# Seven products of a first layer on TensorE: four of them in three float32r passes instead of one float32 product, and three small edits beside it

## The chip, the cores and the metric

One core of a Trainium2 chip runs the whole program. The metric is the device time of one execution in microseconds (us).

## What is computed

A recommendation tower: 1024 samples, each with 39 rows of 16 numbers looked up in tables, three layers of compressed interaction, then a small network. Cut to what matters:

```python
e = jnp.stack([tbl_f[ids[:, f]] for f in range(39)], axis=1)   # 1024 x 39 x 16
x0 = xk = e
for W in (f0, f1, f2):                                         # each to 128 maps
    z = jnp.einsum('bfd,bgd->bfgd', x0, xk).reshape(b, f * g, d)
    xk = jnp.einsum('bpd,pm->bmd', z, W); outs.append(xk)
z = jnp.sum(jnp.concatenate(outs, axis=1), axis=-1)            # 1024 x 384
h = relu(concat([z, dense_ctx]) @ W_top1 + b_top1)             # 512
h = relu(h @ W_top2 + b_top2)                                  # 256
y = h @ W_top3                                                 # 1024 x 1
```

## The kernel before

**Tiling.** The batch is cut into 8 tiles of 128 samples, a tile into 4 chunks of 32, so there are 32 chunks; a chunk has 32 x 16 = 512 columns. "Place 0 to 3" below is a chunk's place in its tile. Work on a chunk g is laid out in 20 slots (`SLOTS`), two halves of 10; slot u of a half handles group k = u mod 10 of four fields (the last of three).

**First layer.** The products of field pairs are formed on 117 partitions (39 fields x 3 distances), in 7 sets: `pairs[:, i]` is loaded by SP (L287) and multiplied in place with `same` by VectorE (L687). TensorE multiplies each of the 7 sets with its weights `ws[:, i]` in float32 into the bank `ps_l1` (L388); this is called first-layer product i. For chunk g+1 they stand in slots 0, 2, 4, ..., 12 of chunk g (`L1_AT`), VectorE's multiplications for chunk g+2 in slots 6 to 18 (`MULT_AT`). The result goes to `x1h` (ScalarE, L567, float32r) and `x1l`, the rest (VectorE, L693).

**Second layer.** In every slot TensorE makes two products of 512 columns, each in three float32r passes (x1h by wh, x1h by wl, x1l by wh, L412), into a ring of 6 banks. Four of the ten groups (`ON_ACT` = 0, 2, 5, 7) are scaled by ScalarE into `prod` (L580), four places of 512 columns a half; the six others are scaled and summed by VectorE into `acc` (L718, L721). GpSimd adds the later three places of `prod` to the first as they come (L353, a "fold"), then halves the sum twice (L358, L362) and adds `acc` to give `x2t` (L370, slots 9 and 19). Between these GpSimd issues the gathers of table rows, one in every even slot (L332; in chunk 0 one in every slot, none from chunk 28 on).

**Third layer and network.** Each chunk's `x2t` is multiplied with `diag` (L421) and copied to `gram` by ScalarE (L602); the products of a tile with `w2` (L432) run in slots 15 to 27 of the next tile's 80, the network's three layers in slots 31 to 43, with the result in `ps_mlp`, copied to `y` and stored (L631, L633). The last tile's run at the end, after everything else (`last_tail`).

**What sets the order.** Every engine has its own instruction queue, written out by hand from these slot tables, and works it in order; semaphores join them. TensorE waits for a ring bank until VectorE or ScalarE has used it. SP's queue loads per chunk `same`, seven `pairs` (each after TensorE has used the last one), `x0t`; behind chunk 2's stands the load of `w2` in one piece (2.5 MB, L315), behind chunk 3's the network's weights (L323).

Of the kernel before, what the change touches and what calls it, by code (L numbers as in the profile page):

```python
# [83 lines left out]
def mults_at(g, u):  # L84
# [46 lines left out]
def build(nc, t_ids, t_first, t_table, t_ctx, t_wu, t_wl, t_w1, t_w2, t_top1, t_b1, t_top2, t_b2, t_top3,  # L131
          t_ident, t_mask, x0_dram, xt_dram, t_out):
    with ExitStack() as ctx:
# [35 lines left out]
        prod = sb("prod", [P, 2, 2, GF * NA * P])  # L169
# [108 lines left out]
        def _(sp):  # L278
            def load_rows(n, pairs_of):
# [31 lines left out]
            for n in range(1, ALL):  # L311
                load_rows(n, range(PAIRS))
                load_x0t(n)
                if n == 2:
                    sp.dma_start(w2[:, :, :], t_w2).then_inc(s_w2, LAND)  # L315
                if n == 3:
                    sp.wait_ge(s_zeros, 1)
                    for dst, src in ((top1[:, :, :],
                                      t_top1[0:3 * P, :].rearrange("(k p) n -> p k n", p=P)),
                                     (top1c[0:CTX, :], t_top1[3 * P:3 * P + CTX, :]),  # L320
                                     (top2[:, :, :], t_top2.rearrange("(k p) n -> p k n", p=P)),
                                     (top3[:, :], t_top3), (b1[:, :], t_b1), (b2[:, :], t_b2)):
# [494 lines left out]
```

## Time and profile before

| | us |
|---|---|
| median of 3 runs | 1320.64 (1319.94 to 1321.01) |
| the profiled execution | 1320.58 |
| its span, first to last instruction | 1318.8 |
| TensorE busy | 1267.8 |
| VectorE busy | 1034.0 |
| GpSimd busy | 990.5 |
| ScalarE busy | 753.4 |
| mean granted TensorE clock | 0.995 |

Durations below are of the one profiled execution. A timeline row gives the start from the span's begin, the duration, engine and line, what is written and read, shapes and count; a bracket at its end gives the engine's idle time before it and what ended that. TensorE's rows overlap: passes of 512 columns last 0.39 us each but start 0.23 us apart, so what one costs is read from starts. The clock is a share of 2.4 GHz: 1.00 is that, 0.50 is 1.2 GHz.

### The profile page before, as it was taken

The page shows a single profiled execution, that of the slowest core. Times are in us where ns is not written, and L with a number is a line of the kernel's source. Part 1 is how long each engine was busy: PE and PEld are TensorE (multiplying, and loading weights), DVE is VectorE, ACT ScalarE, POOL GpSimd, SP SyncE. Part 2 cuts the span into 40 slices and gives each one's busy share as a digit, 9 for nine tenths or more (in the row PEclk, how much of TensorE's full clock was granted, in tenths as well). Part 3 has the DMA queues.
Part 4 walks back from the last instruction along what each step waited for, and adds up shares of the span by engine and source line. Part 5 has one row for each costly group of instructions (what it writes and reads, how often), then busy time and mean ns, then how long its engine had stood idle before and what let it go on. Part 6 is the DMA issues. An engine that isn't in the chain of part 4 may idle for free.

```text
span 1318.8 us, 19719 instructions
## 1 busy us (share of the span) xinstructions
PE 1267.8 (96%) x5616; PEld 972.8 (74%) x5616; DVE 1034.0 (78%) x3248; ACT 753.4 (57%) x2572; POOL 990.5 (75%) x708
## 2 busy tenths in 40 slices
PE   2988999999999999999999999999999999999996
PEld 2666777777777777887778777787777777777785
DVE  3789898678886888778886788867888688877781
ACT  1554666566655666456665566655665566655672
POOL 7889888678885888768886788876888678754562
PEclk9999999999999999999999999999999999999999
DMA  5543222123222422224222242212322133221000
GB/s 180 128 139 91 63 65 68 47 51 67 63 62 51 57 62 63 56 55 63 64 60 55 48 63 68 64 46 56 63 64 61 56 46 70 62 57 45 1 1 1
DMA packets 180448, 81.90 MB, mean 62 GB/s; under 512 B 139642, under 2 KB 149242, under 8 KB 180212
## 3 DMA queue, kind: packets, MB, share of 16 engines
q1 hardware_dynamic: 101742, 70.80, 21.3%
q10 hardware_dynamic: 68358, 7.29, 3.9%
q0 software_dynamic: 10240, 2.58, 2.4%
q8 instruction: 44, 0.72, 0.2%
q14 instruction: 64, 0.52, 0.1%
HBM read 74.12 MB, written 6.49 MB: 61 GB/s over the span
## 4 chain that ended last, share of the span: by engine, by line
PE 85%; DVE 9%; issue 2%; POOL 1%; DMA 1%; ACT 1%; ACTq 1%; SPq 0%; POOLq 0%; DVEq 0%
PE ps_ring L412 57%; PE ps_l L388 14%; DVE acc L721 7%; PE ps_mlp L432 5%; PE ps_ring L421 4%; PE ps_mlp L448 2%; PE ps_mlp L457 1%; POOL emb L332 1%; DVE x1l L693 1%; PE ps_mlp L497 1%; DVE sum_next L698 1%; ACT prod L580 1%; DMA emb<-in_table,rows_of 0%; PE ps_mlp L514 0%; ACTq L545 0%
## 5 line engine op out<-in xcount | busy, mean ns | idle before, releaser
L721 DVE SCALAR_TENSOR_TENSOR acc<-ps_ring,x0t,acc 128x128 f32<-128x128 f32 x2816 | 769.6, 343 | 184.1 <-PE ps_ring L412 184.1
L580 ACT ACTIVATE prod<-ps_ring,x0t 128x128 f32<-128x128 f32 x2048 | 556.1, 383 | 473.0 <-PE ps_ring L412 472.7
L353 POOL TENSOR_TENSOR prod<-prod 128x1024 f32<-128x1024 f32 x192 | 460.2, 2397 | 223.7 <-ACT prod L580 221.8
L412 PE MATMUL ps_ring<-wh,x1h 128*128 128x512 f32 (+1 forms) x1280 | 598.0, 467 | 15.8 <-DVE acc L721 9.7
L412 PE MATMUL ps_ring<-wl,x1h 128*128 128x512 f32 (+1 forms) x1280 | 499.6, 390 | 0.0
L412 PE MATMUL ps_ring<-wh,x1l 128*128 128x512 f32 (+1 forms) x1280 | 498.4, 389 | 0.0
L332 POOL DMA_INDIRECT emb<-in_table,rows_of x320 | 330.6, 1033 | 66.6 <-issue 38.6
L412 PEld LDWEIGHTS ps_ring<-wh,x1h 128*128 128x128 f32 x1280 | 241.7, 189 | 106.7 <-issue 37.4
L412 PEld LDWEIGHTS ps_ring<-wl,x1h 128*128 128x128 f32 x1280 | 242.1, 189 | 76.8 <-issue 34.2
L412 PEld LDWEIGHTS ps_ring<-wh,x1l 128*128 128x128 f32 x1280 | 241.1, 188 | 52.1
L388 PE MATMUL ps_l<-pairs,ws 117*128 117x512 f32 x448 | 228.5, 593 | 0.0
L687 DVE TENSOR_TENSOR pairs<-pairs,same 117x512 f32<-117x512 f32 x224 | 207.6, 929 | 13.6 <-DMA pairs<-x_dram 13.6
L590 ACT ACTIVATE diag<-x0t,mask 128x160 f32<-128x160 f32 x256 | 116.6, 631 | 3.1 <-ACT y L631 3.1
L358 POOL TENSOR_TENSOR prod<-prod 128x512 f32<-128x512 f32 x64 | 100.4, 1569 | 5.0
L388 PEld LDWEIGHTS ps_l<-pairs,ws 117*128 117x128 f32 x448 | 85.0, 190 | 21.8 <-DVE pairs L687 2.1
L421 PE MATMUL ps_ring<-diag,x2t 128*128 128x320 f32 x256 | 89.6, 432 | 1.1 <-POOL x2t L370 1.1
L432 PEld LDWEIGHTS ps_mlp<-gram,w 128*128 128x128 f32 x546 | 74.9, 191 | 18.8 <-issue 13.5
L718 DVE TENSOR_SCALAR acc<-ps_ring,x0t 128x128 f32<-128x128 f32 x128 | 44.4, 348 | 43.3 <-PE ps_ring L412 42.5
L432 PE MATMUL ps_mlp<-gram,w 128*128 128x128 f32 x546 | 75.5, 274 | 0.0
L602 ACT COPY gram<-ps_ring 128x320 f32<-128x320 f32 x128 | 58.5, 457 | 18.9 <-PE ps_ring L421 15.6
L421 PEld LDWEIGHTS ps_ring<-diag,x2t 128*128 128x128 f32 x256 | 47.9, 189 | 27.7 <-issue 18.5
L362 POOL TENSOR_TENSOR prod<-prod 128x256 f32<-128x256 f32 x64 | 49.1, 766 | 5.0
(42 smaller groups left out, 314.5 us busy)
## 6 DMA issues: line engine op xcount, KB each, us to landing
pairs<-x_dram SPq DMA_DIRECT2D x221, 234.0 KB
same<-x_dram SPq DMA_DIRECT2D x32, 234.0 KB
emb<-in_table,rows_of POOLq DMA_INDIRECT x320
xt_dram<-spread ACTq DMA_DIRECT2D x32, 80.0 KB
x0t<-xt_dram SPq DMA_DIRECT2D x32, 80.0 KB, 3.1
gram<-in_w SPq DMA_DIRECT2D x3, 832.0 KB, 7.7
w<-in_w SPq DMA_DIRECT2D x1, 2496.0 KB, 11.0
x_dram<-emb ACTq DMA_DIRECT2D x32, 72.0 KB, 2.7
```

The source lines that it names most:

```text
L332: pool.indirect_dma_start(emb[0:m, n % AHEAD, k, :], None, t_table, bass.IndirectOffsetOnAxis(ap=rows_of[0:m, n, k:k + 1].bitcast(U32), ax ...
L353: nc.gpsimd.tensor_tensor(part[:, :, 0:wide], part[:, :, 0:wide], part[:, :, a * wide:(a + 1) * wide], ALU.add).then_inc(s_fold, 1)
L358: nc.gpsimd.tensor_tensor(part[:, :, 0:2 * P], part[:, :, 0:2 * P], part[:, :, 2 * P:4 * P], ALU.add).then_inc(s_fold, 1)
L388: nc.tensor.matmul(ps_l1[:, :], ws[:, i, :], pairs[:, i, :], start=(i == 0), stop=(i == PAIRS - 1)).then_inc(s_l1, 1)
L412: mm = nc.tensor.matmul(out, x[:, g % 2, P * s:P * s + P], w[:, cols], start=(m == 0), stop=(m == 2))
L421: nc.tensor.matmul(ring("gram", g, s)[:, 0:FC * UB], x2t[:, g % 2, s, :], diag[:, g % 2, s, :, :].rearrange("p f b -> p (f b)"), start=Tru ...
L432: mm = nc.tensor.matmul(ps_mlp[:, 0:P], w2[:, f, :], gram[:, column(f), :], start=(f == 0), stop=(f == FIELDS - 1))
L580: ins = nc.scalar.mul(prod[:, q % 2, i, P * at:P * at + P], ring("y", j, i)[:, P * n:P * n + P], x0t[:, g % 3, f % 4, 2 * h + i, f // 4:f ...
L590: ins = nc.scalar.mul(diag[:, g % 2, :, :, b].rearrange("p s (j k) -> p j s k", j=4), x0t[:, g % 3, :, :, :], mask[:, b:b + 1])
L602: nc.scalar.copy(gram[:, :, at:at + UB], ring("gram", g, s)[:, 0:FC * UB].rearrange("p (f b) -> p f b", b=UB)).then_inc(s_gram, 1)
L687: nc.vector.tensor_tensor(pairs[:, i, :], pairs[:, i, :], same[:, n % 2, :], ALU.mult).then_inc(s_z1, 1)
L721: nc.vector.scalar_tensor_tensor(to, src, x0, to, ALU.mult, ALU.add).then_inc(s_acc, 1)
```

## The change

From chunk 2 on, the first-layer products 1, 3, 5 and 6 (`SPLIT`) are no longer one float32 product each. ScalarE casts the set to float32r (`zh`, in slots 17 of the chunk before, 1, 5 and 7), the rest `zl` = `pairs` - `zh` is formed by VectorE for the first and third of the four (slots 0 and 8) and by GpSimd for the second and fourth (slots 4 and 10), and TensorE makes three float32r passes. `zh` and `zl` have three buffers. The weights of these four sets are split once, in slots 12 and 13 of chunk 0. Besides: `w2` is loaded in 13 pieces and the network's weights in 9 transfers, one or two behind each `pairs` load of chunks 3, 4 and 5; the three later places of `prod` become two places `later` that are used in turn, and ScalarE waits for the fold that frees one; the last tile's result is computed as a row of 128 and stored from one partition.

```diff
+SPLIT = (1, 3, 5, 6)
+SPLIT_FROM = 2
+SPLIT_HIGH_AT = (17, 1, 5, 7)
+SPLIT_LOW_AT = (20, 4, 8, 10)
+LOW_ON_DVE = (0, 2)
+SPLIT_W_AT = 12
+Z_BUFS = 3
+LATER = 2
...
+def splits_at(g, u, at):
+    made = []
+    for v, slot in enumerate(at):
+        n = g + 1 if v else g + (2 if slot < SLOTS else 1)
+        if slot % SLOTS == u and SPLIT_FROM <= n < ALL:
+            made.append((n, v))
+    return made
...
-        prod = sb("prod", [P, 2, 2, GF * NA * P])
+        prod = sb("prod", [P, 2, 2, GF * P])
+        later = sb("later", [P, LATER, 2, GF * P])
...
+        def later_at(q, a):
+            return ((NA - 1) * q + a - 1) % LATER
...
                     sp.dma_start(pairs[:, i, :], pair_of(n, i)).then_inc(s_pair[i], LAND)
+                    if n in W2_WITH and PAIRS * (n - W2_WITH[0]) + i < W2_PARTS:
+                        w2_part(PAIRS * (n - W2_WITH[0]) + i)
+                    if n == TOP_WITH:
+                        top_part(i)
...
-                if n == 2:
-                    sp.dma_start(w2[:, :, :], t_w2).then_inc(s_w2, LAND)
...
-                        nc.gpsimd.tensor_tensor(part[:, :, 0:wide], part[:, :, 0:wide],
-                                                part[:, :, a * wide:(a + 1) * wide], ALU.add
+                        nc.gpsimd.tensor_tensor(part, part, later[:, later_at(q, a), :, :], ALU.add
                                                 ).then_inc(s_fold, 1)
...
+            def take_z_low(n, v):
+                pool.wait_ge(s_zh, split_turn(n, v) + 1)
+                b = split_buf(n, v)
+                nc.gpsimd.tensor_tensor(zl[:, b, :], pairs[:, SPLIT[v], :],
+                                        zh[:, b, :].bitcast(F32), ALU.subtract
+                                        ).then_inc(s_zl_pool, 1)
...
                     gathers_at(g, u)
                     fold(*place(SLOTS * g + u))
+                    for n, v in splits_at(g, u, SPLIT_LOW_AT):
+                        if v not in LOW_ON_DVE:
+                            take_z_low(n, v)
...
+                if n >= SPLIT_FROM and i in SPLIT:
+                    v = SPLIT.index(i)
+                    if n == SPLIT_FROM and v == 0:
+                        pe.wait_ge(s_wsl, 1)
+                    pe.wait_ge(*low_made(n, v))
+                    b = split_buf(n, v)
+                    for m, (w, z) in enumerate(((wsh, zh), (wsl, zh), (wsh, zl))):
+                        mm = nc.tensor.matmul(ps_l1[:, :], w[:, v, :], z[:, b, :],
+                                              start=(first and m == 0), stop=(last and m == 2))
+                    mm.then_inc(s_l1, 1)
...
-                last_layer(t)
+                pe.wait_ge(s_h2, t)
+                for n in range(HID2 // P):
+                    mm = nc.tensor.matmul(ps_mlp[0:1, 0:P], top3[:, n:n + 1], h2[:, n, :],
+                                          start=(n == 0), stop=(n == HID2 // P - 1))
+                mm.then_inc(s_y_ps, 1)
...
+            def take_z_high(n, v):
+                act.wait_ge(s_z1, PAIRS * n + SPLIT[v] + 1)
+                e = split_turn(n, v) - Z_BUFS
+                if e >= 0:
+                    act.wait_ge(s_l1, PAIRS * (SPLIT_FROM + e // len(SPLIT))
+                                + SPLIT[e % len(SPLIT)] + 1)
+                nc.scalar.copy(zh[:, split_buf(n, v), :], pairs[:, SPLIT[v], :]
+                               ).then_inc(s_zh, 1)
...
+                if a > 0 and (NA - 1) * q + a - 1 >= LATER:
+                    act.wait_ge(s_fold, folded((NA - 1) * q + a - 1 - LATER))
...
+            def split_w():
+                dve.wait_ge(s_wsh, 1)
+                for v, i in enumerate(SPLIT):
+                    ins = nc.vector.tensor_tensor(wsl[:, v, :], ws[:, i, :],
+                                                  wsh[:, v, :].bitcast(F32), ALU.subtract)
+                ins.then_inc(s_wsl, 1)
```

GpSimd's queue around the end of a chunk's first half, before: halvings (L358, L362), a gather (L332), x2t (L370), two gathers, the next half's first fold (L353).

```order
L358 TENSOR_TENSOR prod<-prod 128x2x256
L362 TENSOR_TENSOR prod<-prod 128x2x128
L332 DMA emb<-in_table,rows_of 128x16
L370 TENSOR_TENSOR x2t<-prod,acc 128x256
L332 DMA emb<-in_table,rows_of 128x16 x2
L353 TENSOR_TENSOR prod<-prod 128x2x512
```

The same place of GpSimd's queue in the changed kernel:

```order
L421 TENSOR_TENSOR prod<-prod 128x2x256
L425 TENSOR_TENSOR prod<-prod 128x2x128
L397 DMA emb<-in_table,rows_of 128x16
L433 TENSOR_TENSOR x2t<-prod,acc 128x256
L397 DMA emb<-in_table,rows_of 128x16
L439 TENSOR_TENSOR zl<-pairs,zh 117x512
L397 DMA emb<-in_table,rows_of 128x16
L417 TENSOR_TENSOR prod<-prod,later 128x1024
```

The subtraction of the fourth split product has come between the two gathers behind x2t.

TensorE's queue in slot 12, from the end of the slot's second product to the next slot's first, before (L388 is first-layer product 6):

```order
L412 MATMUL ps_ring5<-wh,x1h 128x512 [waits s_prod]
L412 MATMUL ps_ring5<-wl,x1h 128x512
L412 MATMUL ps_ring5<-wh,x1l 128x512
L388 MATMUL ps_l1<-pairs,ws 128x512 [waits s_z1]
L412 MATMUL ps_ring0<-wh,x1h 128x512 [waits s_prod]
```

The same place in the changed kernel:

```order
L497 MATMUL ps_ring5<-wh,x1h 128x512 [waits s_prod]
L497 MATMUL ps_ring5<-wl,x1h 128x512
L497 MATMUL ps_ring5<-wh,x1l 128x512
L468 MATMUL ps_l1<-zh,wsh 128x512 [waits s_zl_pool]
L468 MATMUL ps_l1<-zh,wsl 128x512
L468 MATMUL ps_l1<-zl,wsh 128x512
L497 MATMUL ps_ring0<-wh,x1h 128x512 [waits s_prod]
```

Product 6 waits for GpSimd's semaphore now, not for VectorE's multiplication alone.

VectorE's queue around slots 6 to 10 (L687 a multiplication, L721 the scaled sums of the groups), before:

```order
L721 SCALAR_TENSOR_TENSOR acc<-ps_ring,x0t,acc 128x128 x30
L687 TENSOR_TENSOR pairs<-pairs,same 117x512
L721 SCALAR_TENSOR_TENSOR acc<-ps_ring,x0t,acc 128x128 x8
L687 TENSOR_TENSOR pairs<-pairs,same 117x512
L721 SCALAR_TENSOR_TENSOR acc<-ps_ring,x0t,acc 128x128 x6
```

The same place in the changed kernel:

```order
L851 SCALAR_TENSOR_TENSOR acc<-ps_ring,x0t,acc 128x128 x30
L803 TENSOR_TENSOR pairs<-pairs,same 117x512
L851 SCALAR_TENSOR_TENSOR acc<-ps_ring,x0t,acc 128x128 x8
L828 TENSOR_TENSOR zl<-pairs,zh 117x512
L803 TENSOR_TENSOR pairs<-pairs,same 117x512
L851 SCALAR_TENSOR_TENSOR acc<-ps_ring,x0t,acc 128x128 x6
```

The subtraction of the third split product stands ahead of slot 8's multiplication and of group 9, whose sum x2t waits for.

## Rows read from the trace of the kernel before

**Rows 1.** Page part 1: each engine's busy us, share of span, instructions.
```profile
PE 1267.8 (96%) x5616; PEld 972.8 (74%) x5616; DVE 1034.0 (78%) x3248; ACT 753.4 (57%) x2572; POOL 990.5 (75%) x708
```

**Rows 2.** Timeline of TensorE: start us, us, engine, line, operation, tiles, shapes, count.
```profile
602.86 1.02 PE L388 MATMUL ps_l<-pairs,ws 117*128 117x512 f32 x2
...
603.95 0.39 PE L412 MATMUL ps_ring<-wl,x1h 128*128 128x512 f32 x1
604.18 0.39 PE L412 MATMUL ps_ring<-wh,x1l 128*128 128x512 f32 x1
```

**Rows 3.** Timeline of GpSimd in chunk 23; in brackets idle time, releaser.
```profile
953.12 2.39 POOL L353 TENSOR_TENSOR prod<-prod 128x1024 f32<-128x1024 f32 x1
...
957.77 2.39 POOL L353 TENSOR_TENSOR prod<-prod 128x1024 f32<-128x1024 f32 x1 [1.15 <-ACT prod L580]
...
964.03 1.62 POOL L358 TENSOR_TENSOR prod<-prod 128x512 f32<-128x512 f32 x1
965.73 0.73 POOL L362 TENSOR_TENSOR prod<-prod 128x256 f32<-128x256 f32 x1
...
967.86 0.74 POOL L370 TENSOR_TENSOR x2t<-prod,acc 128x256 f32<-128x256 f32 x1
968.77 0.96 POOL L332 DMA_INDIRECT emb<-in_table,rows_of  x1 [0.16 <-issue]
```

**Rows 4.** Timeline of TensorE in chunk 23, first-layer product 6.
```profile
969.12 1.02 PE L388 MATMUL ps_l<-pairs,ws 117*128 117x512 f32 x2
```

**Rows 5.** Timelines of GpSimd and TensorE, chunks 24, 25, 26 (places 0, 1, 2).
```profile
1005.70 0.96 POOL L332 DMA_INDIRECT emb<-in_table,rows_of  x1 [0.16 <-issue]
...
1006.20 1.02 PE L388 MATMUL ps_l<-pairs,ws 117*128 117x512 f32 x2
...
1048.18 0.96 POOL L332 DMA_INDIRECT emb<-in_table,rows_of  x1 [0.15 <-issue]
...
1050.23 1.02 PE L388 MATMUL ps_l<-pairs,ws 117*128 117x512 f32 x2
...
1090.24 0.96 POOL L332 DMA_INDIRECT emb<-in_table,rows_of  x1 [0.16 <-issue]
...
1090.57 1.02 PE L388 MATMUL ps_l<-pairs,ws 117*128 117x512 f32 x2
```

**Rows 6.** Timeline of VectorE in chunk 23, a multiplication of slot 10.
```profile
965.99 1.02 DVE L687 TENSOR_TENSOR pairs<-pairs,same 117x512 f32<-117x512 f32 x1
```

**Rows 7.** One line each: count, duration ns min/median/max, first and last start, forms.
```profile
L567 ACT CAST x1h<-ps_l x32: 585/587/635, 36.2 to 1249.5; 128x512 fp32r<-128x512 f32 x32
...
L687 DVE TENSOR_TENSOR pairs<-pairs,same x224: 673/692/3079, 29.1 to 1222.7; 117x512 f32<-117x512 f32 x112
...
L358 POOL TENSOR_TENSOR prod<-prod x64: 1268/1623/1707, 62.8 to 1290.8; 128x512 f32<-128x512 f32 x64
```

**Rows 8.** Timelines of GpSimd and TensorE in chunk 1, x2t and product 6.
```profile
108.78 0.75 POOL L370 TENSOR_TENSOR x2t<-prod,acc 128x256 f32<-128x256 f32 x1
...
105.02 1.02 PE L388 MATMUL ps_l<-pairs,ws 117*128 117x512 f32 x2
```

**Rows 9.** Timeline of TensorE: its three longest idle times after 40 us.
```profile
76.98 0.77 PE L412 MATMUL ps_ring<-wh,x1h 128*128 128x512 f32 x1 [4.54 <-ACT prod L580]
...
102.81 0.50 PE L412 MATMUL ps_ring<-wh,x1h 128*128 128x512 f32 x1 [1.70 <-DVE acc L721]
...
117.93 0.79 PE L412 MATMUL ps_ring<-wh,x1h 128*128 128x512 f32 x1 [3.09 <-DVE acc L721]
```

**Rows 10.** Windows: bounds, us, busy (x) PE PEld DVE ACT POOL; PEclk, DMA, GB/s.
```profile
76.90:80.30 3.40, 3.32 (x7) 2.48 (x8) 3.40 (x14) 2.49 (x10) 3.07 (x3) 0.50 0.38 43
102.80:106.20 3.40, 3.39 (x13) 2.47 (x14) 3.40 (x6) 1.68 (x7) 3.32 (x2) 1.00 0.02 2
```

**Rows 11.** DMA to landing, us: of y's issues, of small reads.
```profile
DMA to landing us min/median/max: 7.1/8.0/10.0
...
ctxt<-in_ctxt ACTq DMA_DIRECT2D x8, 8.0 KB, 1.5
```

More of the change, by code:

```diff
@@ L30 @@
 W1_PARTS = 3
+W2_PARTS = 13
+W2_WITH = (3, 4)
+TOP_WITH = 5
 WARM_UP = 16
@@ L209, in build @@
         s_z1 = sem("s_z1")
+        s_zh = sem("s_zh")
+        s_zl_dve = sem("s_zl_dve")
+        s_zl_pool = sem("s_zl_pool")
+        s_wsh = sem("s_wsh")
+        s_wsl = sem("s_wsl")
         s_l1 = sem("s_l1")
@@ L247, in gathered, with split_turn, split_buf, low_made @@
             return s_emb[n % AHEAD], LAND * GATHERS * (n // AHEAD + 1)
+        def split_turn(n, v):
+            return len(SPLIT) * (n - SPLIT_FROM) + v
+        def split_buf(n, v):
+            return split_turn(n, v) % Z_BUFS
+        def low_made(n, v):
+            mine = [w for w in range(len(SPLIT)) if (w in LOW_ON_DVE) == (v in LOW_ON_DVE)]
+            count = len(mine) * (n - SPLIT_FROM) + mine.index(v) + 1
+            return (s_zl_dve if v in LOW_ON_DVE else s_zl_pool), count
+        def later_at(q, a):
+            return ((NA - 1) * q + a - 1) % LATER
+        def folded(v):
+            return (NA + 1) * (v // (NA - 1)) + v % (NA - 1) + 1
         def pair_of(n, i):
@@ L278, in _, with w2_part, top_part @@
         def _(sp):
+            def w2_part(v):
+                fs = slice(FIELDS // W2_PARTS * v, FIELDS // W2_PARTS * (v + 1))
+                sp.dma_start(w2[:, fs, :], t_w2[:, fs, :]).then_inc(s_w2, LAND)
+            def top_part(v):
+                if v == 0:
+                    sp.wait_ge(s_zeros, 1)
+                if v < 3:
+                    pieces = ((top1[:, v, :], t_top1[P * v:P * v + P, :]),)
+                elif v < 5:
+                    k = slice(2 * (v - 3), 2 * (v - 3) + 2)
+                    pieces = ((top2[:, k, :],
+                               t_top2.rearrange("(k p) n -> p k n", p=P)[:, k, :]),)
+                elif v == 5:
+                    pieces = ((top1c[0:CTX, :], t_top1[3 * P:3 * P + CTX, :]), (top3[:, :], t_top3))
+                else:
+                    pieces = ((b1[:, :], t_b1), (b2[:, :], t_b2))
+                for dst, src in pieces:
+                    sp.dma_start(dst, src).then_inc(s_top, LAND)
             def load_rows(n, pairs_of):
@@ L386, in front @@
                     wait(pe, s_sums, n)
-                pe.wait_ge(s_z1, PAIRS * n + i + 1)
-                nc.tensor.matmul(ps_l1[:, :], ws[:, i, :], pairs[:, i, :],
-                                 start=(i == 0), stop=(i == PAIRS - 1)).then_inc(s_l1, 1)
+                first, last = i == 0, i == PAIRS - 1
+                if n >= SPLIT_FROM and i in SPLIT:
[8 more added lines that the diff above has]
+                    mm.then_inc(s_l1, 1)
+                else:
+                    pe.wait_ge(s_z1, PAIRS * n + i + 1)
+                    nc.tensor.matmul(ps_l1[:, :], ws[:, i, :], pairs[:, i, :],
+                                     start=first, stop=last).then_inc(s_l1, 1)
             def emptied(*what):
@@ L574, in products @@
                     act.wait_ge(*x0t_there(g))
+                a = ON_ACT.index(k)
+                if a > 0 and (NA - 1) * q + a - 1 >= LATER:
+                    act.wait_ge(s_fold, folded((NA - 1) * q + a - 1 - LATER))
+                to = later[:, later_at(q, a), :, :] if a else prod[:, q % 2, :, :]
                 for i in range(2):
@@ L656, in _ @@
                         products(j)
+                    for n, v in splits_at(g, u, SPLIT_HIGH_AT):
+                        take_z_high(n, v)
+                    if g == 0 and u == SPLIT_W_AT:
+                        split_w()
                     if g == 0 and u == SECOND_STORE_AT:
@@ L755, in _ @@
                         products(j)
+                    if g == 0 and u == SPLIT_W_AT + 1:
+                        split_w()
+                    for n, v in splits_at(g, u, SPLIT_LOW_AT):
+                        if v in LOW_ON_DVE:
+                            take_z_low(n, v)
                     for n, i in mults_at(g, u):
```

46 lines of the change are left out of this document (29 added, 17 removed).

## The prediction

> **What bounds the kernel now.** I read the page's busy shares first: TensorE is busy 96% of the span, VectorE 78%, GpSimd 75%, ScalarE 57% [rows 1]. Next comes TensorE's own timeline, because only its idle time or its own work can shorten the span. From chunk 2 on it runs the rows of [rows 2] almost without a gap; its three larger gaps all lie early, at 77, 103 and 118 us [rows 9]. So a product that gets cheaper on TensorE is worth its full price, provided that its operand is there when TensorE arrives. The third view is therefore GpSimd's timeline beside TensorE's in one steady chunk [rows 3, 4], since the change makes TensorE wait for GpSimd at two places. The sum is made against the profiled execution, 1320.6 us (span 1318.8 and 1.8 around it), which is also the median of the runs.
>
> **Three passes for one float32 product: a gain on TensorE.** In [rows 2] the product of L388 starts at 602.86, the pass after next at 603.95: 1.09 us for it and one float32r pass. A float32r pass follows the last one 0.23 us later (603.95 to 604.18), so the product costs 0.86 us and its three passes 0.70: 0.16 us saved. 30 chunks x 4 products are changed; the 29 chunks layered from chunk 2 on count here, 116 x 0.16 = **-18.6 us**. Chunk 1 is costed below.
>
> **What the passes need.** Each split product needs zh (a ScalarE cast of 512 columns) and zl (a subtraction of 117x512 with two operands in SBUF; products 0 and 2 on VectorE, 1 and 3 on GpSimd). ScalarE's nearest row is L567 with 0.59 us [rows 7]; 4 x 0.59 = 2.4 us in a chunk of 39 us (the mean distance of TensorE's starts in [rows 4, 5]), on an engine that is 43% idle: nothing. VectorE's nearest is L687, same shape, same kinds of operands: 0.69 us median, 3.08 at most [rows 7]; its average load carries 2 of them. GpSimd's nearest is L358, also 512 elements: 1.27 to 1.71 us, median 1.62 [rows 7]. By load alone GpSimd has room too: 2 x 1.5 us more in 39. But where do they stand in its queue?
>
> **The wait that the change adds.** GpSimd works in order. In chunk 23 [rows 3] it waits at 957.77 for ScalarE's products of slot 5, and from there to the end of x2t at 968.60 every instruction follows the last one: fold, gather, fold, two halvings, gather, x2t. Then comes one gather, to 969.73. The new subtraction of split product 3 stands right behind that gather. TensorE, in the old kernel, starts first-layer product 6, the one that will need it, at 969.12 [rows 4], 0.61 us before GpSimd could even begin. So TensorE waits each chunk, and this is no wait that is paid once: the chain starts again from TensorE's own slot 5, 13.6 us ahead of product 6, and a TensorE that is held at slot 12 hands slot 5 of the next chunk over just as late.
> The price: the 0.61, plus 0.32 because TensorE saves 0.16 twice between slots 5 and 12 and arrives earlier, plus 1.28 for the subtraction undisturbed, plus 0.1 for the semaphore: 2.3 us. I read the same two rows for one chunk at each place in a tile [rows 5]. Place 2: gather ends 1091.20, TensorE starts 1090.57, so 0.63 and again 2.3. Place 0: 1006.66 against 1006.20, 0.46 and 2.2. Place 1, where the third layer's products lengthen TensorE's way: 1049.14 against 1050.23, 1.09 in hand, 0.6.
> To this come meetings of GpSimd and VectorE at SBUF. The row shows one: a VectorE multiplication that needs 0.69 takes 1.02 at 965.99 [rows 6], since it ends only after GpSimd's halving of 965.73 has ended at 966.46, and the other way round L358 takes 1.62 at 964.03 [rows 3] where 1.27 would do [rows 7]. The change puts another such VectorE operation just there (slot 8), so the next multiplication slides between GpSimd's two halvings and holds up the second one. I take 0.5 us a chunk for it; at place 1, where x2t follows VectorE closely, 0.8. At place 3 the subtraction of split product 1 (1.3 to 1.6 us) also stands before the fold of 957.77, whose idle time is 1.15: 0.3 more.
> (The Trainium skill, "SBUF — State Buffer", section "SBUF: two separate sides", says that the port pair that VectorE and GpSimd share is locked for a whole instruction and the later one is fully blocked. It speaks against this change, which adds such instructions on both engines. By it a meeting costs up to a whole instruction of the other; without it the sum would be 1351.)
> Sum of the waits: place 3, 7 chunks x 3.1; place 2, 7 x 2.8; place 0, 6 x 2.65; place 1, 6 x 1.4; in the last three split chunks there are no more gathers ahead of it and I take 0.6 together: **+66 us**. Without any meetings they are 7 x 2.4 + 7 x 2.3 + 6 x 2.2 + 6 x 0.6 + 0.2 = 50.
> The wait for split product 1 (slot 6) lies inside the same stretch, after slot 5, and isn't added again; so do VectorE's subtractions for 0 and 2, if late.
>
> **Chunk 1.** Here GpSimd is late: it has gone from one instruction to the next since its first gather, and ends x2t of this half at 109.53, while TensorE starts product 6 at 105.02 [rows 8]. The two new subtractions (2 x 1.45), the gather between and some meeting put product 3's operand at about 114.0, 9 us after TensorE was there. TensorE stands idle meanwhile; so VectorE catches up, and the gap of 3.09 at 117.93 with the 3.4 us at half clock behind it (1.7 lost) [rows 9, 10] should go: 9.0 - 4.8 = **+4.2 us**, all from chunk 1.
>
> **Weights in pieces.** At 77 us TensorE waits 4.54 us for ScalarE [rows 9], whose queue stood behind the transfers while w2 (2.5 MB) was landing, and 3.4 us at half clock follow [rows 10]. Pieces should end that, 6.2 us. But the time is bought for a TensorE that then waits for GpSimd until 114 anyway: **0**. Were GpSimd not in the way, it would be -6.2. The added splitting of ws (four casts of 128 columns, four subtractions) lies in chunk 0 and is covered by the same wait.
>
> **Two places for later products.** ScalarE now waits, before group 2, 5 or 7, for the fold two groups back. The fold of slot 2's products starts at 953.12 and ends at 955.51, before TensorE is through with slot 5, whose products GpSimd awaits at 957.77 [rows 3]; its place is wanted again only for slot 7. 0, and behind it in the ScalarE queue nothing moves. The folds read one piece less spread out; 2.39 us is kept.
>
> **The last result as a row.** The old transfer of y writes 128 separate values and lands after 7.1 us at least [rows 11], and nothing else is under way. One row of 512 bytes lies between a small read, 1.5 us [rows 11], and what it costs now. Its single piece is like the read's few, so I take 2.4, nearer to that: 7.1 - 2.4 less 0.2 for a wider copy, **-4.5 us** (from -5.4 to 0.2).
>
> **Sum:** 1320.6 - 18.6 + 66 + 4.2 - 4.5 = 1367.7, so **1368 us**, 3.6% slower. Without meetings at the port 1351; with every one a whole instruction longer, about 1385.
>
> **Rivals.**
> A, faster: the wait for zl isn't there, because GpSimd's chain from slot 5 turns out to be elastic. It decides at 2.3 us: once GpSimd reaches the subtraction 2.3 us sooner after slot 5, the waits vanish and 1320.6 - 18.6 + 4.2 - 4.5 = 1302 remains (1295 if chunk 1 profits of the pieces too). For it: on average GpSimd has room, 25% idle [rows 1]. Against it: in [rows 3] none of that idle time lies between 957.77 and 969.73, and the distance repeats from tile to tile within 0.1 us. 0.12, and 0.02 that part of it brings the time within 0.2% of before.
> B, slower still: the waits bring the clock down. After idle gaps of 4.54 and 3.09 us the clock stood at 0.50 for 3.4 us; after one of 1.70 it stayed at 1.00 [rows 9, 10]. The new gaps are 2 to 3 us, between these. A drop costs 1.7 us; in 20 chunks that is 34: 1402. Half of them 1385. For it: 3.09 was enough once. Against it: ring banks that VectorE frees late will split a wait in two pieces, each below 1.7 to 2. 0.17 for 1385 or more.
> (The Trainium skill, "TensorE: Matmul & The Clock Gate", section "A second HAM failure mode: psum-queue depth-cycling", tells of short idles between groups that let the clock swing at every turn; by it this rival is the result. The trace bears it out at 3.09 us and not at 1.70.)
> C: the change does less than it says, split products not on TensorE's path but VectorE becomes the bound (each meeting 3 us as in L687's longest row). 26 x 3 on top of the passes: within the range of B; 0.03, counted there.
>
> **Numbers.** The forecast, 1345 to 1385: 0.62. B and C: 0.2. A: 0.12. Between A and the forecast, waits of 20 to 40 us in all, 1320 to 1345: 0.06. For 8 in 10 the range takes the forecast, the nearer half of B and the upper part of the piece in between: 1335 to 1400. A difference of 0.2% is about what can be told from no change. Slower 0.84, same 0.03, faster 0.13.
>
> **What would show it.** Right: TensorE idle before the first pass of split product 3, released by GpSimd's zl, 2 to 3 us in about 20 chunks and under 1.5 at place 1; three passes 0.70 us long; each tile of four chunks some 7.4 us longer (10.0 of waits less 16 x 0.16); the last transfer landing in under 3 us; no idle of 4.5 us at 77. Wrong: GpSimd's subtraction ending before TensorE arrives in steady chunks, or many stretches at clock 0.5 after 140 us.

## The result, and the profile after

1381.0 us (1380.7 to 1382.7) against 1320.3 (1319.9 to 1321.0) for the kernel before on the same chip: ratio 1.0464, 95% interval 1.0448 to 1.0481. The change makes the kernel 4.6% slower; 1368 was forecast, range 1335 to 1400.

The first two parts of the page after, which answer to [rows 1]: TensorE lost 4 points of its share, the other three each gained 2 to 4.

```profile
PE 1273.9 (92%) x5736; PEld 989.7 (72%) x5736; DVE 1124.9 (82%) x3312; ACT 816.6 (59%) x2696; POOL 1088.4 (79%) x768
...
PE 55%; POOL 24%; DVE 12%; issue 6%; ACT 2%; ACTq 0%; DMA 0%; POOLq 0%; SPq 0%
```

The second line is the chain of work that ended last: a quarter of it is GpSimd's. The list of waits says where they meet (engine, tile, line, then the releaser; us in total, times, longest):

```profile
PE ps_l L468 <- POOL zl L439: 51.2, 37, 8.7
PE ps_ring L497 <- DVE acc L851: 14.8, 37, 0.9
ACT later L687 <- POOL prod L417: 5.4, 2, 3.2
```

L468 is the line of a split product's three passes, L439 GpSimd's subtraction. TensorE's timeline in chunk 23, from slot 2 to the product of slot 12, answers to [rows 2] and [rows 4]:

```profile
1004.35 0.40 PE L468 MATMUL ps_l<-zh,wsh 117*128 117x512 f32 x1
1004.59 0.40 PE L468 MATMUL ps_l<-zh,wsl 117*128 117x512 f32 x1
1004.82 0.39 PE L468 MATMUL ps_l<-zl,wsh 117*128 117x512 f32 x1
1005.05 0.40 PE L497 MATMUL ps_ring<-wh,x1h 128*128 128x512 f32 x1
...
1012.34 0.50 PE L468 MATMUL ps_l<-zh,wsh 117*128 117x512 f32 x1 [0.68 <-POOL zl L439]
...
1022.34 0.51 PE L497 MATMUL ps_ring<-wh,x1h 128*128 128x512 f32 x1 [0.43 <-DVE acc L851]
...
1026.33 0.50 PE L468 MATMUL ps_l<-zh,wsh 117*128 117x512 f32 x1 [1.62 <-POOL zl L439]
```

Where nothing waits the three passes take 1004.35 to 1005.05, 0.70 us. Slot 6's product waits 0.68, the ring in slot 11 0.43, slot 12's product 1.62. A wait in brackets is shorter than the shift it makes: from the pass before, 1024.31, to 1026.33 are 2.02 us where 0.23 would do, so 1.79.

GpSimd in the same chunk, the queue of [rows 3]:

```profile
1011.01 1.28 POOL L439 TENSOR_TENSOR zl<-pairs,zh 117x512 fp32r<-117x512 f32 x1
1012.24 2.41 POOL L417 TENSOR_TENSOR prod<-prod,later 128x1024 f32<-128x1024 f32 x1
1014.81 1.23 POOL L397 DMA_INDIRECT emb<-in_table,rows_of  x1 [0.16 <-POOL prod L417]
1016.35 2.39 POOL L417 TENSOR_TENSOR prod<-prod,later 128x1024 f32<-128x1024 f32 x1 [0.31 <-ACT later L687]
1018.82 1.62 POOL L421 TENSOR_TENSOR prod<-prod 128x512 f32<-128x512 f32 x1
1020.52 1.07 POOL L425 TENSOR_TENSOR prod<-prod 128x256 f32<-128x256 f32 x1
1021.75 0.95 POOL L397 DMA_INDIRECT emb<-in_table,rows_of  x1 [0.16 <-issue]
1022.72 1.16 POOL L433 TENSOR_TENSOR x2t<-prod,acc 128x256 f32<-128x256 f32 x1
1024.03 0.96 POOL L397 DMA_INDIRECT emb<-in_table,rows_of  x1
1025.01 1.27 POOL L439 TENSOR_TENSOR zl<-pairs,zh 117x512 fp32r<-117x512 f32 x1
```

and VectorE beside it, which answers to [rows 6]:

```profile
1018.51 0.78 DVE L828 TENSOR_TENSOR zl<-pairs,zh 117x512 fp32r<-117x512 f32 x1
1019.21 1.78 DVE L803 TENSOR_TENSOR pairs<-pairs,same 117x512 f32<-117x512 f32 x1
1020.92 1.63 DVE L851 SCALAR_TENSOR_TENSOR acc<-ps_ring,x0t,acc 128x128 f32<-128x128 f32 x6
```

From 1012.24 on GpSimd runs, with one pause of 0.31 us, until the subtraction of slot 10 ends at 1026.28, and TensorE goes on 0.05 us later. Three things in these rows are larger than before: the second halving 1.07 (0.73), x2t 1.16 (0.74), and VectorE's multiplication of slot 8, 1.78 us (0.69). It ends at 1020.99, after GpSimd's first halving has ended (1020.44); the second halving, in its turn, ends 0.60 us after that. The pause of 0.31 at 1016.35 is new in kind: GpSimd there waits for ScalarE, whose products come late since TensorE was held in slot 6. TensorE is held there at place 3 and in chunk 2 only; at the other places it doesn't wait in slot 6.

**Where the 60.5 us of span went** (1318.8 to 1379.3), read from the start of each chunk's first ring product in both traces. Up to chunk 2: +6.5. Chunks 2 to 27: +59.5. Chunks 28 to 31: +0.5. The end: -6.0. In the steady part a chunk at place 3 is longer by 3.20 us, at place 2 by 2.49 (chunk 2 by 3.08), at place 0 by 1.77, at place 1 by 1.13 (2.42 and 1.95 in two of the six). With the 0.64 that four cheaper products give back, the waits are 3.84, 3.13, 2.41 and 1.77 us.

### The profile page after: what moved, and what is told of

Its sections match the earlier page's. It is cut to its first block, busy times and chain, and to the rows that moved or that the text cites. A ratio compares the mean times of both kernels' runs of the same rounds, so it can differ in the third digit from the quotient of the medians.

```text
span 1379.3 us, 20530 instructions
## 1 busy us (share of the span) xinstructions
PE 1273.9 (92%) x5736; PEld 989.7 (72%) x5736; DVE 1124.9 (82%) x3312; ACT 816.6 (59%) x2696; POOL 1088.4 (79%) x768
## 4 chain that ended last, share of the span: by engine, by line
PE 55%; POOL 24%; DVE 12%; issue 6%; ACT 2%; ACTq 0%; DMA 0%; POOLq 0%; SPq 0%
PE ps_ring L497 37%; POOL emb L397 11%; DVE acc L851 7%; POOL prod L417 6%; PE ps_l L468 5%; PE ps_mlp L517 4%; POOL zl L439 3%; DVE pairs L803 3%; POOL x2t L433 3%; PE ps_l L473 3%; PE ps_ring L506 3%; PE ps_mlp L533 1%; ACT later L687 1%; POOL prod L421 1%; PE ps_mlp L542 1%
## 5 line engine op out<-in xcount | busy, mean ns | idle before, releaser
L687 ACT ACTIVATE later<-ps_ring,x0t 128x128 f32<-128x128 f32 x1536 | 416.8, 382 | 338.6 <-PE ps_ring L497 330.9
L417 POOL TENSOR_TENSOR prod<-prod,later 128x1024 f32<-128x1024 f32 x192 | 461.0, 2401 | 186.9 <-ACT later L687 184.3
L497 PE MATMUL ps_ring<-wh,x1h 128*128 128x512 f32 (+1 forms) x1280 | 574.8, 449 | 21.5 <-DVE acc L851 14.8
L803 DVE TENSOR_TENSOR pairs<-pairs,same 117x512 f32<-117x512 f32 x224 | 242.2, 1083 | 13.2 <-DMA pairs<-x_dram 13.1
L687 ACT ACTIVATE prod<-ps_ring,x0t 128x128 f32<-128x128 f32 x512 | 139.0, 383 | 117.5 <-PE ps_ring L497 117.5
L473 PE MATMUL ps_l<-pairs,ws 117*128 117x512 f32 x208 | 106.3, 596 | 0.0
L468 PE MATMUL ps_l<-zh,wsh 117*128 117x512 f32 x120 | 52.8, 440 | 51.9 <-POOL zl L439 51.2
L665 ACT CAST zh<-pairs 117x512 fp32r<-117x512 f32 x120 | 80.2, 669 | 0.0
L439 POOL TENSOR_TENSOR zl<-pairs,zh 117x512 fp32r<-117x512 f32 x60 | 77.1, 1285 | 1.0
L468 PEld LDWEIGHTS ps_l<-zh,wsh 117*128 117x128 f32 x120 | 22.6, 188 | 75.6 <-POOL zl L439 67.5
```

Source lines behind the costliest of these rows:

```text
L417: nc.gpsimd.tensor_tensor(part, part, later[:, later_at(q, a), :, :], ALU.add).then_inc(s_fold, 1)
L439: nc.gpsimd.tensor_tensor(zl[:, b, :], pairs[:, SPLIT[v], :], zh[:, b, :].bitcast(F32), ALU.subtract).then_inc(s_zl_pool, 1)
L468: mm = nc.tensor.matmul(ps_l1[:, :], w[:, v, :], z[:, b, :], start=(first and m == 0), stop=(last and m == 2))
L473: nc.tensor.matmul(ps_l1[:, :], ws[:, i, :], pairs[:, i, :], start=first, stop=last).then_inc(s_l1, 1)
L497: mm = nc.tensor.matmul(out, x[:, g % 2, P * s:P * s + P], w[:, cols], start=(m == 0), stop=(m == 2))
L687: ins = nc.scalar.mul(to[:, i, P * n:P * n + P], ring("y", j, i)[:, P * n:P * n + P], x0t[:, g % 3, f % 4, 2 * h + i, f // 4:f // 4 + 1])
```

## The experiments

My theory: TensorE waits for GpSimd's subtraction because it ends a chain without slack; the added load is the smaller part. Rivals: load and meetings at SBUF make it dear wherever it stands (load), or other parts of the change cost as much. The runs were spread over three chips, on which the medians of the kernel before were 1319.8 (runs 1 to 4), 1320.5 (5 to 8) and 1319.4 (9 to 12).

**1. GpSimd's subtractions left out.** The third pass of the second and fourth split product reads zh instead of zl, which leaves part of the result out.

```diff
-                        if v not in LOW_ON_DVE:
-                            take_z_low(n, v)
...
+                    third = zl if v in LOW_ON_DVE else zh
+                    for m, (w, z) in enumerate(((wsh, zh), (wsl, zh), (wsh, third))):
```

> GpSimd's two subtractions per chunk are left out; TensorE still makes three passes for all four products, the third pass of products 3 and 6 reading zh once more instead of zl (so the output lacks those low parts). Theory P (TensorE waits because GpSimd's subtraction stands too late in its queue): the waits at slots 6 and 12 vanish, 1303 us (1295 to 1312). Theory M (three passes are no cheaper than the float32 product): 1315 or more even without waits, since only the last transfer's 6 us are left as a gain. Theory L (it is the added load and the meetings at the SBUF port that cost) says the same as P here.

Measured 1328.7 us (1326.6 to 1331.9), ratio 1.0076 (1.0054 to 1.0098). So GpSimd's subtractions cost 52 us, but without them the kernel isn't at the 1303 that I expected. The rows say what is next, chunk 23, VectorE and then TensorE in slot 11:

```profile
976.83 1.12 DVE L822 TENSOR_TENSOR zl<-pairs,zh 117x512 fp32r<-117x512 f32 x1
977.88 1.78 DVE L797 TENSOR_TENSOR pairs<-pairs,same 117x512 f32<-117x512 f32 x1
979.58 1.63 DVE L845 SCALAR_TENSOR_TENSOR acc<-ps_ring,x0t,acc 128x128 f32<-128x128 f32 x6
...
981.00 0.51 PE L491 MATMUL ps_ring<-wh,x1h 128*128 128x512 f32 x1 [0.78 <-DVE acc L845]
```

VectorE is behind by its own subtraction (1.12) and by a multiplication of 1.78 instead of 0.69, and its sums free the ring bank late.

**2. The same subtractions made, but TensorE doesn't wait for them** (ScalarE and SP do, before they overwrite what is read; the third pass reads zh).

```diff
-                    pe.wait_ge(*low_made(n, v))
+                    if v in LOW_ON_DVE:
+                        pe.wait_ge(*low_made(n, v))
+                    else:
+                        pe.wait_ge(s_zh, split_turn(n, v) + 1)
```

> GpSimd makes the same two subtractions at the same places, but TensorE doesn't wait for them (its third pass reads zh again for products 3 and 6, so the output lacks those low parts); the buffers' reuse waits for them instead. Theory P: within 8 us of the kernel without the subtractions, 1303 to 1312, because GpSimd has room on average and only TensorE's wait cost. Theory L: the load and the meetings are still there, so the time stays over 1350.

1334.5 us (1333.5 to 1335.5). 46.5 of the 52 us are TensorE's wait, 6 are GpSimd's load and its meetings. The time is not at 1303 to 1312, for the reason of the first run, but it is within 8 us of that run and far from the 1350 of the rival of load: the theory holds against it.

**3. The fourth subtraction in slot 7 instead of 10**, ahead of x2t and its gathers, and its cast in slot 5 instead of 7.

```diff
-SPLIT_HIGH_AT = (17, 1, 5, 7)
-SPLIT_LOW_AT = (20, 4, 8, 10)
+SPLIT_HIGH_AT = (17, 1, 5, 5)
+SPLIT_LOW_AT = (20, 4, 8, 7)
```

> Everything as in the changed kernel, but the fourth split product's subtraction stands in slot 7 of GpSimd's queue (ahead of a gather, x2t and another gather) instead of slot 10, and its cast in slot 5. Theory P: it ends some 2.1 us earlier after slot 5, so the last wait of a chunk goes from 1.6 us (idle) to nearly nothing, what is left is the wait for product 3 and part of the ring waits: 1335 (1325 to 1348). Theory L: no change, 1381.

1344.1 us (1343.4 to 1345.1): 37 us come back by moving one subtraction with its cast, and the waits for GpSimd's zl fall from 51.2 us to 9.5, while those for VectorE's sums rise from 14.8 to 21.4:

```profile
PE ps_ring L497 <- DVE acc L851: 21.4, 42, 3.7
PE ps_l L468 <- POOL zl L439: 9.5, 9, 3.9
```

**4 and 5. No split at all; then the four splits without any subtraction.** The first keeps the rest of the change. In the second the third pass always reads zh.

```diff
-SPLIT_FROM = 2
+SPLIT_FROM = ALL
```

> No product is split; the pieces of the weights, the two places for later products and the last row stay. By the prediction's terms 1320.3 - 5.9 for the end (as measured in the changed kernel) = 1314 if the pieces bring nothing, 1308 if the stop of 4.5 us at 77 us and the half clock behind it go. If the wait for a place in later takes over the stop, it stays at 1314.

1315.7 us (1313.3 to 1319.4, 10 runs), ratio 0.9975 (0.9959 to 0.9991).

> All four subtractions a chunk are left out, VectorE's too; the casts stay and the third pass of every split product reads zh again (the output lacks the low parts). Without GpSimd's two alone the time was 1328.7, not 1303, and TensorE waited 0.8 and 0.3 us a chunk for ring banks that VectorE frees. Theory V (VectorE's subtraction in slot 8, and the multiplication that it pushes into GpSimd's halvings, hold those banks up): the waits go and the passes' full 0.16 x 116 shows against the kernel without splits, 1315.7 - 18.6 = 1297 (1293 to 1302). Theory S (ScalarE's four casts hold the banks up, or a pass on 117 rows is dearer than 0.23): 1310 or more.

1303.4 us (1301.7 to 1304.6), ratio 0.9869 (0.9851 to 0.9887), between the two ranges that I had set. These two make a ledger. The passes bring 1315.7 - 1303.4 = 12.3 us, not 18.6. VectorE's two subtractions a chunk cost 1328.7 - 1303.4 = 25.3, GpSimd's load 5.8, TensorE's wait for it 46.5: together 65.3, from 1315.7 to 1381.0. The ledger holds for this order of adding the parts; in another order a part may count for more or less. The traces bear out the 25.3: 24.0 of it stand in TensorE's slots 10 and 11, where VectorE frees a ring bank late.

Why 12.3: against the run without splits a chunk at place 1 or 0 is shorter by 0.60 and 0.44, at place 2 or 3 by 0.35 only. The rows of slots 17 to 19 in chunk 22 of the fifth run, ScalarE and TensorE:

```profile
935.92 0.67 ACT L662 CAST zh<-pairs 117x512 fp32r<-117x512 f32 x1
...
936.43 0.49 ACT L706 COPY gram<-ps_ring 128x320 f32<-128x320 f32 x1
...
936.97 0.19 PEld L494 LDWEIGHTS ps_ring<-wh,x1h 128*128 128x128 f32 x1 [0.31 <-ACT gram L706]
```

ScalarE's copy of the third layer's product frees a ring bank, and the cast of split product 0 stands ahead of it. TensorE's slot 19 is 0.26 us longer there than without splits, for an instruction on the engine that is idlest of all. Over the chunks slot 19 gives back 5.1 us of what the passes save.

**6 and 7. Subtractions earlier, where nothing waits for their chain** (three splits, then two; one subtraction in slot 14 of the chunk before, one in slot 4; in the sixth product 1's on VectorE in slot 0).

```diff
-SPLIT = (1, 3, 5, 6)
-SPLIT_FROM = 2
-SPLIT_HIGH_AT = (17, 1, 5, 7)
-SPLIT_LOW_AT = (20, 4, 8, 10)
-LOW_ON_DVE = (0, 2)
+SPLIT = (1, 3, 6)
+SPLIT_FROM = 3
+SPLIT_HIGH_AT = (-8, -7, 1)
+SPLIT_LOW_AT = (0, -6, 4)
+LOW_ON_DVE = (0,)
...
-        n = g + 1 if v else g + (2 if slot < SLOTS else 1)
+        n = g + (1 if slot >= 0 else 2)
```

A negative slot is one of the chunk before: -6 is its slot 14. The seventh run has `(3, 6)`, `(-7, 1)`, `(-6, 4)` and no subtraction on VectorE.

> Three products split (1, 3, 6), from chunk 3 on, nothing left out. Product 1's subtraction on VectorE in slot 0, product 3's on GpSimd in slot 14 of the chunk before, product 6's on GpSimd in slot 4, each where GpSimd stood idle for 1.1 us or more in the profile before; none in slot 8 of VectorE. Theory P with V (place in the queue decides): 84 x 0.16 = 13 us below the kernel without splits: 1302 (1299 to 1309). Theory L (load and port meetings): above 1315.

> Only products 3 and 6 split, from chunk 3 on, both subtractions on GpSimd in slots 14 (chunk before) and 4, nothing left out. P with V: 56 x 0.16 = 9 us below the kernel without splits, 1307 (1304 to 1311). Theory L: 1315 or more.

Both missed: 1345.8 us (1345.3 to 1347.4) and 1344.6 (1343.8 to 1346.9). TensorE never waits for a zl there; the largest new wait of the seventh is for VectorE's sums:

```profile
PE ps_ring L497 <- DVE acc L851: 40.6, 46, 3.6
```

GpSimd and VectorE where chunk 23 of that run begins:

```profile
965.44 2.40 POOL L417 TENSOR_TENSOR prod<-prod,later 128x1024 f32<-128x1024 f32 x1
...
965.23 3.18 DVE L803 TENSOR_TENSOR pairs<-pairs,same 117x512 f32<-117x512 f32 x1
968.32 2.15 DVE L851 SCALAR_TENSOR_TENSOR acc<-ps_ring,x0t,acc 128x128 f32<-128x128 f32 x8
...
970.27 0.50 PE L497 MATMUL ps_ring<-wh,x1h 128*128 128x512 f32 x1 [0.89 <-DVE acc L851]
```

A multiplication of 0.69 takes 3.18: it ends only after GpSimd's whole fold, 965.44 to 967.84, though its own row starts 0.21 us before the fold's. The subtraction of slot 14 has moved GpSimd's folds so that they meet VectorE's multiplications of slots 12 to 18. A free stretch of GpSimd's queue is not a free place if VectorE's two-operand instructions stand beside it.

**8. No split, six places in `later` instead of two.**

> No product split, six places for later products instead of two, so that ScalarE waits for none. The stop of 2.5 us at 76 us in the kernel without splits ends with ScalarE waiting for a fold. If the two places cost that: 1.2 us less idle and, if the clock then holds, 1.7 more: 1313 (1310 to 1315). If they cost nothing: 1315.7.

1309.6 us (1308.0 to 1317.5, 7 runs), ratio 0.9943 (0.9914 to 0.9973), 6 us under the fourth run. Two of its seven runs took 1316.1 and 1317.5, as long as the fourth run's. From chunk 5 on the chunks of the two are equal to the hundredth nearly everywhere; the difference arises in chunks 0 and 1 (8.5 us in the traces, and 1.6 ahead of chunk 0; chunks 2 to 4 give back 2.9). The fourth run's TensorE has gaps of 2.49 and 1.47 us there that end with ScalarE's `later`, and one of 3.10 at 117.6; the eighth's longest is 1.33. With two places ScalarE waits there for GpSimd, which is late in the first chunks, and TensorE waits for ScalarE. In the changed kernel these rows stand where the stop of 4.54 us was [rows 9]:

```profile
75.10 2.17 ACT L687 ACTIVATE later<-ps_ring,x0t 128x128 f32<-128x128 f32 x8 [3.21 <-POOL prod L417]
...
76.39 0.47 PE L497 MATMUL ps_ring<-wh,x1h 128*128 128x512 f32 x1 [3.57 <-ACT later L687]
```

**9 and 10. Subtractions where VectorE has no multiplication (slots 1 to 5) or on VectorE in slot 0**, six places, from chunk 3 on: products 1 and 6, then 1, 3 and 6.

```diff
+SPLIT = (1, 6)
+SPLIT_FROM = 3
+SPLIT_HIGH_AT = (-3, 1)
+SPLIT_LOW_AT = (0, 4)
+LOW_ON_DVE = (0,)
+LATER = 6
```

The tenth has `(1, 3, 6)`, `(-3, -3, 1)` and `(0, 1, 4)`; -3 is slot 17 of the chunk before.

> Six places for later products; only first-layer products 1 and 6 in three passes, from chunk 3 on. Product 1's subtraction stands on VectorE in slot 0, product 6's on GpSimd in slot 4; VectorE has no two-operand multiplication in slots 1 to 5, so no meeting at SBUF. By my reading of the last two runs (what costs is where GpSimd's subtraction meets VectorE's multiplications, and that it ends a chain somebody waits for) nothing waits here, and 58 cheaper products x 0.16 us come off the 1309.6 us of the unsplit kernel with six places: 1300.5 (1297 to 1306). The rival, that VectorE or GpSimd is too full for any added subtraction wherever it stands: 1310 or more.

> As the run before, with product 3 split as well and its subtraction on GpSimd in slot 1, also in the stretch without VectorE's multiplications. By placing: 87 x 0.16 = 13.9 us off 1309.6, so 1296 (1293 to 1305); a little may be given back, since GpSimd's fold of slot 2's products then starts up to 1.3 us later in a chain with 1.15 us of idle time. By the rival (too little room on GpSimd): 1310 or more.

1310.1 us (1309.1 to 1310.4), ratio 0.9932 (0.9914 to 0.995), and 1319.8 (1318.2 to 1320.6). By the numbers that I set, both fall to the rival; the rows show that it isn't load. In neither is there a wait of TensorE for a zl in the steady part, nor a much longer one for VectorE's sums (10.4 and 13.6 us in all, 10.0 in the eighth). The tenth waits 9.2 us for `gram` instead, in 21 pieces. The ninth run's chunks are shorter than the eighth's by 0.29 at place 1 and 0.13 at place 0, as two cheaper products should make them at place 1 (0.32), but by 0.03 and 0.01 at places 2 and 3. The tenth's timeline at the end of chunk 22, ScalarE and TensorE:

```profile
948.01 1.18 ACT L665 CAST zh<-pairs 117x512 fp32r<-117x512 f32 x2
...
949.04 0.48 ACT L709 COPY gram<-ps_ring 128x320 f32<-128x320 f32 x1
949.58 0.44 PE L497 MATMUL ps_ring<-wh,x1h 128*128 128x384 f32 x1 [0.52 <-ACT gram L709]
```

Two casts stand ahead of the copy now, and the step of TensorE in slot 19 that takes 0.53 us in the eighth run and 0.69 in the ninth takes 1.20. So by the rows it is ScalarE's casts in slot 17 that eat the gain: slot 19 costs the ninth 3.8 us in all, and the tenth 10.0 more (some 0.5 at places 1, 2 and 3). Against that stand 4.4 that the third split product saves; with 0.9 elsewhere the tenth run is 6.5 us longer than the ninth from chunk 3 to the last. What the ninth still gained in its steady part, 4.3 us from chunk 4 on, it had lost in chunk 2, which is 6.0 us longer: GpSimd is still late there, one subtraction more delays its folds, and TensorE waits 1.95 us with 3.4 us at half clock behind it. Casts behind the gram copy, and splits from chunk 4 on, were not tried; my estimate from these rows (56 products x 0.16 off 1309.6) is some 9 us, to about 1301.

**11. The changed kernel with six places.**

> The changed kernel with six places for later products in place of two, nothing else. In the unsplit kernel two places cost 6 us, all at 74 us. Here GpSimd's late chain of chunk 1 sets TensorE's course until 115 us anyway, so this time should be hidden: 1381 to 1378. If ScalarE's waits for a place in later are part of what holds the steady chunks too, 5 us or more come off: under 1376.

1383.2 us (1382.1 to 1384.3). Nothing comes back: what two places cost alone is hidden behind GpSimd's late chain of chunk 1. TensorE goes on behind that chain at 116.0 us here and at 115.6 in the changed kernel, although its gaps ahead of it are others.

**12. The eighth run's kernel with `w2` and the network's weights in single transfers.**

> Unsplit kernel with six places for later products, but w2 in one transfer behind chunk 2's loads and the network's weights in six behind chunk 3's, as in the kernel before. If the pieces are what ends the 4.5 us stop at 77 us and the half clock behind it: 1309.6 + 6.2 = 1316 (1312 to 1318). If the pieces bring nothing: 1309.6 (1308 to 1311).

1315.6 us (1314.0 to 1316.9, 10 runs), 6.0 over the eighth. As much as expected, but its profile doesn't show the expected stop: TensorE's gap at 77 us is 1.57 there, and another one has come at 50 us, behind a multiplication of VectorE that took 3.36 us. That meeting made chunk 0 late, so `w2`'s single transfer was issued at 72.76, between the two stores in ScalarE's queue (72.37 and 72.84) instead of ahead of both (67.22 and 70.40 in the kernel before), and the stores took 0.44 and 1.36. So the medians fit the 6 us, but this profile shows another early loss of about that size, and the cause isn't settled. What the traces do show is the stores' own time, in the kernel before with `w2` in one piece just ahead of them, and in the changed kernel:

```profile
70.40 4.12 ACTq L545 DMA_DIRECT2D x_dram<-emb  x2
```

```profile
69.62 1.06 ACTq L634 DMA_DIRECT2D x_dram<-emb  x2
```

The best kernel that computes the whole result is the eighth, 1309.6 us, with the ninth equal to it.

## Why the prediction was right, and where it was not

**The wait: right.** GpSimd's chain of [rows 3] has no slack behind slot 5, the subtraction ends 14.04 us after that slot's fold begins, and TensorE waits each chunk. The second and third run show that it is this wait (46.5 us) and this place (37 us). Rival A's condition, an elastic chain, is refuted.

**Its size: 10.5 us short.** For chunks 2 to 27 the forecast's terms come to 49.0 (65.6 of waits less 26 x 0.64), the traces to 59.5. By place 3.84, 3.13, 2.41, 1.77 against 3.1, 2.8, 2.65, 1.4. Two steps of the prediction failed.

The larger one is ScalarE's casts, "on an engine that is 43% idle: nothing". The cast for split product 0 stands in slot 17 ahead of a copy of `gram` that frees a ring bank, and TensorE waits for that bank in slot 19. At the end of chunk 23 (PEld is the weight load that opens TensorE's next product):

```profile
1036.80 0.67 ACT L665 CAST zh<-pairs 117x512 fp32r<-117x512 f32 x1
1037.31 0.48 ACT L709 COPY gram<-ps_ring 128x320 f32<-128x320 f32 x1
...
1037.85 0.19 PEld L497 LDWEIGHTS ps_ring<-wh,x1h 128*128 128x128 f32 x1 [0.29 <-ACT gram L709]
```

Slot 19 is 0.23 to 0.26 us longer than before in 12 of the 13 chunks at places 2 and 3. In chunks 9 and 21, at place 1, it is longer by 1.27 and 0.83; there ScalarE came late also beside store issues of 1.96 and 1.41 us, and I didn't find out why these took so long. Together slot 19 makes 5.1 of the 10.5 us.

The other is "the wait for split product 1 (slot 6) lies inside the same stretch and isn't added again". At place 3 and in chunk 2 it holds up TensorE by 0.95 us ahead of slot 7, whose products ScalarE hands to GpSimd: the pause of 0.31 at 1016.35, inside the stretch that was to have none. Eight chunks have it, so it makes some 2.5 us. A wait that lies inside a longer one is not free when the longer one's releaser depends on it.

The meetings were a little short as well: the second halving and x2t lost 0.34 and 0.42 in chunk 23, 0.76 for the 0.5 that I took. What remains, some 3 us with the meetings counted in, I haven't traced to one step: outside slot 19 place 1 is 2.2 us over the forecast in all, place 0 1.4 under it. (By the Trainium skill, "SBUF — State Buffer", section "SBUF: two separate sides", the later instruction is blocked for the whole of the other. The rows agree in the length, 1.78 us where 0.69 would do beside a halving, 3.18 beside a fold; in the second case the blocked one's row starts 0.21 us first.)

**"So do VectorE's subtractions": right for this kernel, wrong for the rival.** They lie inside the wait for GpSimd here, as far as the rows tell: TensorE's 0.43 us in slot 11 stand ahead of the longer wait in slot 12, whose end GpSimd sets. No run takes VectorE's subtractions away alone. Once GpSimd's wait is away they cost 25 us, so rival A's 1302 was never to be had: 1328.7 was measured. I priced what would remain from the sum, not from what is late next.

**The passes.** 0.70 for 0.86 us stands in the rows. 18.6 us was their worth only for TensorE alone; 12.3 arrived, mainly because of the cast in slot 17: the fifth run shows its price without any subtraction. The idle share of an engine said nothing on what stands behind the new instruction in its queue.

**Chunk 1.** The operand of split product 3 was forecast for 114.0 and ended at 115.55, 1.5 late; up to chunk 2 it is +6.5 for +4.2. It is the step of slot 6 again: TensorE is held there until 99.47, ScalarE's products come late, and GpSimd, which was to go from one instruction to the next, waits 2.08 us for them:

```profile
104.94 2.38 POOL L417 TENSOR_TENSOR prod<-prod,later 128x1024 f32<-128x1024 f32 x1 [2.08 <-ACT later L687]
...
114.28 1.27 POOL L439 TENSOR_TENSOR zl<-pairs,zh 117x512 fp32r<-117x512 f32 x1
115.60 0.50 PE L468 MATMUL ps_l<-zh,wsh 117*128 117x512 f32 x1 [1.50 <-POOL zl L439]
```

The gap of 3.09 at 118 is gone, as forecast.

**Weights in pieces and two places: the sum was near, the reasons partly wrong.** The ScalarE queue's stop went (4.12 to 1.06), but TensorE stands at the same spot for 3.57 us, since a place in `later` isn't free. I had read that wait's price from chunk 23 only, where it is 0 still; in chunks 0 and 1 GpSimd is late. Here both are covered by chunk 1's wait (for the two places the eleventh run shows it, for the pieces no run does); apart, two places cost 6.0 us (the eighth), which I had put at 0 without naming that cover, and the pieces may be worth as much (the twelfth).

**The last row: -6.0 for -4.5.** Between the end of the copy and the end of the span 7.6 us became about 1.6: one row of 512 bytes costs what [rows 11]'s small read does, the lower end of my bound. The last rows after:

```profile
1377.50 0.25 ACT L743 COPY y_row<-ps_mlp 1x128 f32<-1x128 f32 x1 [0.69 <-PE ps_mlp L596]
1377.79 0.27 ACTq L745 DMA_DIRECT2D out<-y_row  x1
```

**Rival B, the clock: refuted.** From 140 to 1370 us the granted clock is 1.00 in the windows after, which answer to [rows 10]:

```profile
94.90:98.30 3.40, 0.00 (x0) 0.00 (x0) 2.39 (x1) 0.00 (x0) 3.22 (x3) 0.50 0.03 2
...
140.00:1370.00 1230.00, 1168.84 (x5318) 912.24 (x5318) 1026.44 (x3054) 750.99 (x2493) 974.84 (x674) 1.00 0.25 54
```

The clock is at half only from 77.8 to 81.2 us, behind a gap of 3.57 that ended at 76.4, and from 94.9 to 105.1, which begins inside the gap of 8.75 that ended at 99.5. The steady gaps are 1.63 at most, on the side of the 1.70 at which it had stayed at full speed. (The Trainium skill, "TensorE: Matmul & The Clock Gate", section "A second HAM failure mode: psum-queue depth-cycling", tells of frequent short idles that let the clock swing. The trace doesn't show that here, for idles of up to 1.63 us once or more in every chunk.)

**Taken together:** the forecast's mechanism and sign held and its 1368 is 13 us short: 10.5 in the steady chunks, half of it at ScalarE's casts, 2.3 up to chunk 2, 1.8 in the last chunks, less 1.5 at the end.

## What to carry to other kernels

An operation that moves from the busiest engine to helpers is worth what the helpers' queues allow: ask of each added instruction what stands behind it in its own queue, and who waits for that, above all where a copy frees a bank. Then ask what is late once the first wait is away, and price that before calling it the upper end. An engine's idle share answers neither.

## What the runs showed that I had not expected

- A VectorE multiplication of two SBUF operands took 0.69, 1.78 or 3.18 us, by which GpSimd instruction it met; moving one GpSimd subtraction by three slots, with its cast, saved 37 us.
- A cast of 0.67 us on ScalarE, an engine 41% idle, made TensorE's step in slot 19 0.16 us longer and the pass behind it 0.10, a second cast the step 0.51 more (0.53, 0.69, 1.20).
- Two places instead of six cost nothing from chunk 5 on and 6 us before.
- An early multiplication of VectorE meets a fold in every profile. In six of the fourteen (runs 3, 5, 7, 10, 11 and 12) it is the one at 48 us, it takes 3.1 to 3.5 us, and TensorE then stands idle for 3.4 to 3.7; in the others it is mostly a later one, and TensorE's gap is 2.7 at most. The kernel before took 1312.1 to 1313.5 us in 5 of the 45 runs made beside the experiments. So differences of some us in the first 60 us of single profiles are not a kernel's own.
